# One written-out table of stages for a two-block transformer kernel: second sequence's projections and loads in the prologue, maxima rows issued by SyncE

**Profiler page.** How to read it: one execution, slowest core, us unless ns; L and a number is a source line. 1 busy time by engine, 2 the same in 40 slices (tenths; PEclk the granted TensorE clock), 3 DMA queues, 4 the chain that set the end, 5 groups by cost and what they waited for, 6 DMA issues and landing times.

```text
span 323.9 us, 4780 instructions
## 1 busy us (share of the span) xinstructions
PE 255.5 (79%) x1784; PEld 145.0 (45%) x1802; DVE 180.1 (56%) x390; ACT 147.5 (46%) x271; POOL 43.8 (14%) x54
## 2 busy tenths in 40 slices
PE   3779999799467889279989899887997766748676
PEld 2765657358012344134534444543643433436356
DVE  6643317658979758337889757983131533250331
ACT  1213241542005476236665577569386342724442
POOL 1200420806001072000100010020010012000120
PEclk9999999999758999969999999999899795776979
DMA  7999900037410015620030002000003000200000
GB/s 205 393 131 173 169 2 0 0 98 177 134 55 5 3 51 148 133 63 2 2 92 9 6 3 87 14 5 0 18 17 84 2 3 2 78 20 21 0 0 32
DMA packets 15456, 19.71 MB, mean 61 GB/s; under 512 B 3234, under 2 KB 13474, under 8 KB 14442
## 3 DMA queue, kind: packets, MB, share of 16 engines
q1 hardware_dynamic: 15014, 19.22, 23.8%
q10 hardware_dynamic: 420, 0.20, 0.2%
HBM read 16.19 MB, written 3.03 MB: 59 GB/s over the span
## 4 chain that ended last, share of the span: by engine, by line
PE 54%; DVE 25%; ACT 7%; DMA 7%; issue 5%; SPq 1%; POOL 0%; ACTq 0%; DVEq 0%; POOLq 0%
PE ps L1172 47%; DVE neg_max L1050 7%; DMA Qs<-max_rows 4%; DVE normed L863 4%; DVE neg_max L1059 3%; ACT region L766 3%; PE ps L1430 2%; PE ps L1200 2%; DVE routed L1007 1%; DVE stats L847 1%; DMA Qs<-q_scr 1%; DMA x_sb<-in_x 1%; ACT max_rows L752 1%; PE ps L1375 1%; DVE mean_var L850 1%
## 5 line engine op out<-in xcount | busy, mean ns | idle before, releaser
L766 ACT ACTIVATE region<-ps 128x512 f32<-128x512 f32 (+1 forms) x160 | 86.7, 595 | 51.7 <-PE ps L1172 51.2
L1050 DVE TENSOR_REDUCE neg_max<-ps 128x2 f32<-128x1024 f32 x64 | 77.4, 1222 | 27.1 <-PE ps L1172 26.1
L1172 PE MATMUL ps<-Qs,k_room 128*128 128x256 bf16 x256 | 42.3, 283 | 10.8 <-DMA Qs<-max_rows 7.2
L1172 PE MATMUL ps<-k_room,Qs 128*128 128x512 bf16 x111 | 38.7, 426 | 7.5 <-DVE neg_max L1050 4.9
L1172 PE MATMUL ps<-region,V 128*32 128x256 f32 x512 | 41.3, 401 | 0.8 <-DMA Qs<-q_scr 0.5
L582 POOL TENSOR_TENSOR rstd<-var_eps,minus_half 128x2 f32<-128x2 f32 (+1 forms) x12 | 9.7, 811 | 218.0 <-DVE var_eps L852 218.0
L1172 PEld LDWEIGHTS ps<-Qs,k_room 128*128 128x128 bf16 x256 | 22.3, 100 | 30.4 <-ACT region L766 15.9
L1172 PEld LDWEIGHTS ps<-region,V 128*32 128x32 f32 x512 | 10.6, 109 | 22.7 <-issue 20.2
L1059 DVE TENSOR_REDUCE neg_max<-ps 128x8 f32<-128x616 f32 x16 | 12.0, 792 | 13.4 <-PE ps L1172 13.3
L1172 PEld LDWEIGHTS ps<-k_room,Qs 128*128 128x128 bf16 x128 | 11.7, 102 | 17.0 <-DVE neg_max L1050 13.1
L752 ACT ACTIVATE max_rows<-ps 24x256 bf16<-24x256 bf16 (+1 forms) x12 | 4.5, 374 | 31.1 <-PE ps L1375 31.1
(11 more groups left out here) (159 smaller groups left out, 344.7 us busy)
## 6 DMA issues: line engine op xcount, KB each, us to landing
Qs<-q_scr SPq DMA_DIRECT2D x24, 192.0 KB
k_room<-k_scr SPq DMA_DIRECT2D x4, 576.0 KB
k_room<-in_pad SPq DMA_DIRECT2D x2, 896.0 KB
Qs<-in_pad SPq DMA_DIRECT2D x4, 448.0 KB
q_scr<-q_parts SPq DMA_DIRECT2D x8, 192.0 KB, 2.0
region<-in_w_hidden SPq DMA_DIRECT2D x1, 1344.0 KB, 7.3
w_attn<-in_w_attn SPq DMA_DIRECT2D x1, 896.0 KB, 10.5
k_scr<-k_parts SPq DMA_DIRECT2D x2, 384.0 KB, 2.4
```

Source lines behind the costliest of these rows:

```text
L766: nc.scalar.activation(probs[0:rows_, s % UNITS, j0:j0 + CT // 2, :], ps[0:rows_, EXP0 + e % 2, :].rearrange("p (j n) -> p j n", n=TU), AC ...
L1050: nc.vector.tensor_reduce(neg_max[:, b, t, h:h + MH], ps[:, bank:bank + MH, :], axis=AX, op=ALU.max, negate=True).then_inc(max_read, 1)
L1172: return nc.tensor.matmul(out, lhsT, rhs, start=start, stop=stop)
```

**Starting point.**

| what | value |
|---|---|
| median of 3 runs (lowest, highest) | 326.23 us (324.36, 326.57) |
| profiled execution: its own time, its span | 325.7 us, 323.9 us |
| granted PE clock, mean | 0.910 of full speed |
| busy: PE, DVE, ACT, POOL | 255.5, 180.1, 147.5, 43.8 us |
| DMA | 19.71 MB, 61 GB/s on average |

**Computes.**

```python
# block 0: attention to 77 context rows, a router over 3 experts, a gate
nx = layer_norm(x) * gamma + beta
evidence = softmax(nx @ Wq @ (ctx @ Wk).T / sqrt(128)) @ (ctx @ Wv)
combined = concat([nx, evidence, cond])
probs = softmax(combined @ router_W + router_b)              # 3 experts
expert_out = silu(combined @ e_w1 + e_b1) @ e_w2 + e_b2      # per expert, 256 hidden
g = sigmoid(silu(combined @ gate_w1 + gate_b1) @ gate_w2 + gate_b2)
x = x + g * (sum(expert_out * probs) @ out_w + out_b)
# block 1: modulated self-attention (16 heads of 8), cross-attention, MLP
shift1, scale1, gate1, shift2, scale2, gate2 = silu(cond) @ ada_w + ada_b
h = layer_norm(x) * (1 + scale1) + shift1
x = x + (mha(h @ wq, h @ wk, h @ wv) @ self_o_w + self_o_b) * gate1
h = layer_norm(x) * norm2_g + norm2_b
x = x + mha(h @ q_w, ctx @ kv_k, ctx @ kv_v) @ cross_o_w + cross_o_b
h = layer_norm(x) * (1 + scale2) + shift2
x = x + (gelu(h @ mlp_w1 + mlp_b1) @ mlp_w2 + mlp_b2) * gate2
```

**Modification.**

`plan` goes; a table ORDER has every stage by hand, and `stages_in` reads it. Some steps that were part of a stage get a place of their own: the bias sums of the experts (`expert_bias`), the folding of the gates (`fold`), `add_bias`, and on SP `send_keys`, `send_queries`, `load_keys`, `load_queries`, `load_cross` and `rows`. In words:

- `rows` issues the DMA of the maxima on SP, after ACT's copy; ACT issued it before.
- The first group is split and turned in two halves (self.0.0.0 and self.0.0.1, four heads each), and the first tiles' products begin with the first half's heads.
- `stats:1.1` to `values:1` stand between the first eleven maxima, before the first `exp`; 13 maxima stand before it instead of 12. The loads of sequence 1 stand between the row DMAs.
- `weights:2` (gates and output biases) moves ahead of `hidden:0.4`; the context keys and values become `weights:3`. ACT copies them, POOL splits the keys (`context_parts`); DVE did both.
- `add_bias` waits for the norm of the same rows, not for the residual.
- In the first block the first expert tile, the route and the evidence of sequence 1 change places; `expert` waits for the expert's hidden layers only.
- Later stages stand in other places, in the last units too: `project:self.3` before the norm of cross.1, the cross tiles by halves.

```diff
+ORDER = """
+scores:0 bias:0 scores_norm:0 scores_T:0 scores:1 evidence:0 bias:1 route:0 route_norm:0 hidden:0.0 scores_norm:1
+scores_T:1 hidden:0.1 hidden:0.2 hidden:0.3 weights:0 weights:1 weights:2 expert_bias:0 fold:0 hidden:0.4 hidden:0.5
+expert:0.0 hidden:0.6 evidence:1 gate:0 expert:0.1 route:1 expert:0.2 fold:1 expert:0.3 gated:0 hidden:1.0
+hidden:1.1 stats:1.0 route_norm:1 apply:1.0 hidden:1.2 hidden:1.3 norm_T:1.0 add_bias:self.1 keys:0 add_bias:self.0
+queries:0 send_keys:0 expert_bias:1 send_queries:0 load_keys:0.0 load_queries:0 load_queries:1 hidden:1.4 hidden:1.5
+weights:3 values:0 hidden:1.6 gate:1 expert:1.0 expert:1.1 expert:1.2 expert:1.3 gated:1 max:0 context_parts:0 max:1
+max:2 load_keys:0.1 max:3 max_split:self.0.0.0 max_T:self.0.0.0 stats:1.1 max:4 apply:1.1 max:5 rows:self.0.0.0
+max:6 norm_T:1.1 keys:1 max:7 queries:1 max:8 max_split:self.0.0.1 max:9 values:1 max:10 max_T:self.0.0.1 load_exp:0
+rows:self.0.0.1 send_keys:1 send_queries:1 load_keys:1.0 max:11 load_queries:2 max:12 exp:self.0.0.0.0 max:13
+exp:self.0.0.1.0 max:14 max:15 exp:self.0.0.2.0 weigh:self.0.0.0.0 exp:self.0.0.0.1 exp:self.0.0.3.0
+max_split:self.0.1 max:16 weigh:self.0.0.1.0 max_T:self.0.1 max:17 exp:self.0.0.1.1 rows:self.0.1 weigh:self.0.0.0.1
+max:18 weigh:self.0.0.2.0 exp:self.0.0.2.1 max:19 weigh:self.0.0.3.0 load_queries:3 exp:self.0.0.3.1 max:20
+exp:self.0.1.0.0 max:21 weigh:self.0.0.1.1 max:22 exp:self.0.1.0.1 weigh:self.0.0.2.1 max:23 weigh:self.0.0.3.1
+load_keys:1.1 keep:self.0.0 exp:self.0.1.1.0 max:24 weigh:self.0.1.0.0 add_bias:self.3 max:25 exp:self.0.1.1.1
+exp:self.0.1.2.0 add_bias:self.2 max_split:self.1.0 exp:self.0.1.2.1 max:26 max_T:self.1.0 exp:self.0.1.3.0
+weigh:self.0.1.0.1 max:27 rows:self.1.0 weigh:self.0.1.1.0 weigh:self.0.1.1.1 values_T:self.0.0 exp:self.0.1.3.1
+max:28 weigh:self.0.1.2.0 exp:self.1.0.0.0 max:29 weigh:self.0.1.2.1 exp:self.1.0.0.1 max:30 weigh:self.0.1.3.0
+exp:self.1.0.1.0 max:31 weigh:self.0.1.3.1 exp:self.1.0.1.1 keep:self.0.1 max_split:self.1.1 weigh:self.1.0.0.0
+max_T:self.1.1 max:32 values_T:self.0.1 rows:self.1.1 max:33 weigh:self.1.0.0.1 exp:self.1.0.2.0 heads_T:self.0
+max:34 weigh:self.1.0.1.0 exp:self.1.0.2.1 project:self.0 weigh:self.1.0.1.1 exp:self.1.0.3.0 stats:2.0 max:35
+exp:self.1.0.3.1 apply:2.0 max:36 exp:self.1.1.0.0 max:37 norm_T:2.0 exp:self.1.1.0.1 weigh:self.1.0.2.0
+weigh:self.1.0.2.1 query:0 max:38 weigh:self.1.0.3.0 max:39 exp:self.1.1.1.0 exp:self.1.1.1.1 load_cross:0
+add_bias:cross.0 max_split:self.2.0 weigh:self.1.0.3.1 keep:self.1.0 exp:self.1.1.2.0 max:40 max_T:self.2.0
+weigh:self.1.1.0.0 rows:self.2.0 max:41 max:42 weigh:self.1.1.0.1 exp:self.1.1.2.1 max:43 weigh:self.1.1.1.0
+exp:self.1.1.3.0 values_T:self.1.0 exp:self.1.1.3.1 weigh:self.1.1.1.1 max:44 weigh:self.1.1.2.0 exp:self.2.0.0.0
+cross_max:0.0 cross_max:0.1 cross_max:0.2 max:45 exp:self.2.0.0.1 cross_max:0.3 max_split:cross.0.0 exp:self.2.0.1.0
+weigh:self.1.1.2.1 weigh:self.1.1.3.0 max:46 exp:self.2.0.1.1 max:47 max_T:cross.0.0 max_split:self.2.1
+weigh:self.1.1.3.1 keep:self.1.1 exp:self.2.0.2.0 values_T:self.1.1 weigh:self.2.0.0.0 rows:cross.0.0 max:48
+max_T:self.2.1 max:49 weigh:self.2.0.0.1 heads_T:self.1 rows:self.2.1 exp:self.2.0.2.1 project:self.1
+exp:self.2.0.3.0 max:50 weigh:self.2.0.1.0 exp:self.2.0.3.1 exp:cross.0.0.0.0 stats:2.1 apply:2.1 weigh:self.2.0.1.1
+weigh:self.2.0.2.0 exp:cross.0.0.0.1 weigh:self.2.0.2.1 norm_T:2.1 max:51 add_bias:cross.1 exp:cross.0.1.0.0
+weigh:self.2.0.3.0 query:1 exp:cross.0.1.0.1 weigh:self.2.0.3.1 keep:self.2.0 exp:self.2.1.0.0 max:52
+weigh:cross.0.0.0.0 values_T:self.2.0 load_cross:1 exp:self.2.1.0.1 exp:self.2.1.1.0 max:53 weigh:cross.0.0.0.1
+keep:cross.0.0 max:54 exp:self.2.1.1.1 weigh:cross.0.1.0.0 values_T:cross.0.0 max:55 exp:self.2.1.2.0
+weigh:cross.0.1.0.1 max_split:self.3.0 keep:cross.0.1 max:56 weigh:self.2.1.0.0 max_T:self.3.0 rows:self.3.0
+cross_max:1.0 max:57 cross_max:1.1 values_T:cross.0.1 exp:self.2.1.2.1 cross_max:1.2 cross_max:1.3
+max_split:cross.1.0 exp:self.2.1.3.0 weigh:self.2.1.0.1 heads_T:cross.0 max:58 exp:self.2.1.3.1 weigh:self.2.1.1.0
+max_T:cross.1.0 exp:self.3.0.0.0 project:cross.0 stats:3.0 rows:cross.1.0 exp:self.3.0.0.1 weigh:self.2.1.1.1 max:59
+exp:self.3.0.1.0 apply:3.0 max:60 weigh:self.2.1.2.0 exp:self.3.0.1.1 norm_T:3.0 max:61 weigh:self.2.1.2.1
+exp:self.3.0.2.0 weigh:self.2.1.3.0 add_bias:mlp.0 max:62 max:63 max_split:self.3.1 weigh:self.2.1.3.1 mlp_up:0.0
+keep:self.2.1 mlp_up:0.1 weigh:self.3.0.0.0 max_T:self.3.1 exp:self.3.0.2.1 values_T:self.2.1 rows:self.3.1
+weigh:self.3.0.0.1 heads_T:self.2 exp:self.3.0.3.0 weigh:self.3.0.1.0 project:self.2 stats:2.2 weigh:self.3.0.1.1
+exp:self.3.0.3.1 weigh:self.3.0.2.0 exp:cross.1.1.0.0 apply:2.2 add_bias:cross.2 weigh:self.3.0.2.1 norm_T:2.2
+exp:cross.1.1.0.1 weigh:self.3.0.3.0 query:2 exp:cross.1.0.0.0 exp:cross.1.0.0.1 weigh:self.3.0.3.1 keep:self.3.0
+exp:self.3.1.0.0 mlp_down:0 exp:self.3.1.0.1 load_cross:2 weigh:cross.1.1.0.0 values_T:self.3.0 weigh:cross.1.1.0.1
+keep:cross.1.1 exp:self.3.1.1.0 weigh:cross.1.0.0.0 values_T:cross.1.1 exp:self.3.1.1.1 weigh:cross.1.0.0.1
+keep:cross.1.0 exp:self.3.1.2.0 weigh:self.3.1.0.0 exp:self.3.1.2.1 cross_max:2.0 cross_max:2.1 weigh:self.3.1.0.1
+values_T:cross.1.0 cross_max:2.2 exp:self.3.1.3.0 cross_max:2.3 heads_T:cross.1 weigh:self.3.1.1.0
+max_split:cross.2.0 weigh:self.3.1.1.1 exp:self.3.1.3.1 weigh:self.3.1.2.0 weigh:self.3.1.2.1 weigh:self.3.1.3.0
+max_T:cross.2.0 weigh:self.3.1.3.1 rows:cross.2.0 keep:self.3.1 project:cross.1 values_T:self.3.1 stats:3.1
+heads_T:self.3 exp:cross.2.1.0.0 apply:3.1 add_bias:mlp.1 project:self.3 stats:2.3 exp:cross.2.1.0.1 apply:2.3
+norm_T:3.1 weigh:cross.2.1.0.0 weigh:cross.2.1.0.1 norm_T:2.3 add_bias:cross.3 keep:cross.2.1 query:3 load_cross:3
+values_T:cross.2.1 exp:cross.2.0.0.0 weigh:cross.2.0.0.0 exp:cross.2.0.0.1 weigh:cross.2.0.0.1 keep:cross.2.0
+mlp_up:1.0 mlp_up:1.1 cross_max:3.0 cross_max:3.1 cross_max:3.2 cross_max:3.3 max_split:cross.3.0 values_T:cross.2.0
+max_T:cross.3.0 rows:cross.3.0 mlp_down:1 heads_T:cross.2 exp:cross.3.0.0.0 project:cross.2 exp:cross.3.0.0.1
+stats:3.2 apply:3.2 weigh:cross.3.0.0.0 weigh:cross.3.0.0.1 exp:cross.3.1.0.0 keep:cross.3.0 exp:cross.3.1.0.1
+values_T:cross.3.0 weigh:cross.3.1.0.0 weigh:cross.3.1.0.1 keep:cross.3.1 norm_T:3.2 values_T:cross.3.1
+heads_T:cross.3 project:cross.3 add_bias:mlp.2 stats:3.3 mlp_up:2.0 mlp_up:2.1 apply:3.3 add_bias:mlp.3 norm_T:3.3
+mlp_up:3.0 mlp_up:3.1 mlp_down:2 mlp_down:3
+"""
...
-        def plan():
...
+        def stages_in(order):
+
+            stages, tiles = [], []
+            for word in order.split():
+                name, fields = word.split(":")
+                at = tuple(int(f) if f.isdigit() else f for f in fields.split("."))
+                if name == "exp" and at[0:4] not in tiles:
+                    tiles.append(at[0:4])
+                if name in ("exp", "weigh"):
+                    at = (tiles.index(at[0:4]), at[4])
+                elif name in ("cross_max", "expert", "hidden", "stats", "apply", "norm_T", "mlp_up", "load_keys"):
+                    at = tuple(at)
+                elif len(at) == 1:
+                    at = at[0]
+                stages.append((name, at))
+            return stages, tiles, list(dict.fromkeys(t[0:3] for t in tiles))
+
+        STAGES, TILES, GROUPS = stages_in(ORDER)
 
...
+        def split_heads(kind, u, g, *half):
+
+            if kind == "cross":
+                return 0, NH
+            return (g * HG + half[0] * CT, CT) if half else (g * HG, HG)
...
-            def restack_self(b):
-                units = (2 * b, 2 * b + 1)
+            def send_keys(b):
                 sp.wait_ge(k_split, b + 1)
                 sp.dma_start(k_scr[b].rearrange("i p n -> p i n"), k_parts[:, :, :]).then_inc(k_out, 16)
+
+            def send_queries(b):
+                units = (2 * b, 2 * b + 1)
                 sp.wait_ge(q_split, Q_SPLITS[("queries", b)] + 1)
                 for u in units:
                     sp.dma_start(q_scr[u].rearrange("i p n -> p i n"),
                                  q_parts[:, :, u % 2 * TU:(u % 2 + 1) * TU]).then_inc(q_out, 16)
-                sp.wait_ge(k_out, 16 * (b + 1))
-                k_rows(b, 0)
-                sp.wait_ge(q_out, 16 * Q_WRITES[("queries", b)])
-                q_rows(units[0], units[0])
-                k_rows(b, 1)
-                q_rows(units[1], units[1])
+
+            def load_keys(b, half):
+
+                if half == 0:
+                    sp.wait_ge(k_out, 16 * (b + 1))
+                k_rows(b, half)
+
+            def load_queries(u):
+
+                if u % 2 == 0:
+                    sp.wait_ge(q_out, 16 * Q_WRITES[("queries", u // 2)])
+                q_rows(u, u)
 
             def restack_cross(u):
                 sp.wait_ge(q_split, Q_SPLITS[("query", u)] + 1)
```

(48 more changed lines are left out.)

275 lines of the change are left out of this document (79 added, 196 removed).

**After the run.** The kernel now needs 3.9% less time.

The changed kernel takes **313.35 us** as a median of 4 runs (312.46 to 314.60); the kernel before, run beside it, 326.40 (324.36 to 328.19). The ratio is **0.9605, 95% interval 0.9536 to 0.9673**: faster by 4%. The forecast was 312, within 302 to 321. The profiled execution spans 310.9 us where that of before spanned 323.9: 13.0 less.

What follows compares the result with a forecast made beforehand. It found no engine busy throughout: a chain of waits, 54% through TensorE, with a hole at 132 to 139.25 us. -6.2 - 1.5 - 2.5 - 4.1 = -14.3 from 325.7 gave 311.4, 312 as a median, range 302 to 321.

Steps and rivals of the forecast that it cites:

- Part 1: Prologue up to 85 us: the shorter norm and the cost of moved products taken together as 0, with -2 to +2.
- Part 2: Up to the first score products: they come at 105.5 instead of 99.47 us, 6.0 later (3 to 10).
- (c): Rival: projections stay at the lower clock through the maxima, DVE waits for each, loads go out later; 318 us, chance 0.12.
- Part 3: First score products to the hole's end: 27.6 us, ending at 133.1 instead of 139.25, -6.2 us with part 2.
- low clock behind the hole: After TensorE's idle stretch of 132 to 139.25 us: its lower clock there goes, over some two slots, -1.5 us.
- Part 4: The middle, 139.25 to 262 us: fewer small TensorE waits, ACT's lost DMA issue counted at nothing; -2.5 us.
- Part 5: The last unit, after 262 us: norm starts 2 us earlier, two norms 1.05 us shorter each; -4.1 us.
- (b): Rival: the hole only moves, rows of self.0.1 wait the full 10 us behind loads; 320 us, chance 0.14.
- (e): Rival: slower, maxima rows stand behind a bulk load wherever one is issued shortly before; about 331 us at five waits, chance 0.06.

Runs made afterwards that it cites:

- u2: The changed kernel with GpSimd's bias sums waiting for the new x again, as before, and not for the norm that reads it: 321.34 us.
- a4: The changed kernel with 42 extra unused products spread over TensorE's idle time from 82 to 102 us: 311.40 us.
- u3: The changed kernel with sequence 1's keys and queries loaded in one piece ahead of the rows of self.0.1 on SP's queue: 322.36 us.
- u5: The changed kernel with sequence 1's norm, projections, sends and loads put back into the loop between the score products, as before: 321.31 us.
- u6: The changed kernel with the old order from the first products of self.1.0 to the last copy of values (self.3.1): 315.63 us.
- u1: The changed kernel with the rows of maxima issued by ACT as before, SP's list otherwise the same: 320.29 us.
- u7: The changed kernel with rows issued by ACT, SP still waiting for the copied maxima at each rows place before its loads: 314.86 us.

**Why the prediction was right, step by step.**

**Part 1, prologue, 0 (-2 to +2): right, by two things that cancel.** Norm 1.0 starts at 61.47 instead of 58.62, 2.85 us later, where I had 1 to 2 for the moved products, and it is 2.69 shorter, as forecast. The first maximum comes 0.74 us earlier, which is less than this stretch varies among the runs (83.6 to 87.1). I had put the shorter norm down to the table's order. u2, which keeps that order, shows that the new wait makes it: without the wait the norm takes 3.84 us and the first maximum comes at 89.08.

**Part 2, first score products, +6.0: too small by 3.1.** They stand at 108.62, not 105.5. The step that failed is "I take 3, since DVE has up to one maximum queued at each": DVE waited for the projections at their doubled length, 2.81 and 2.27, together 5.1 for the 3. a4 measures the low clock's part, 3.25 us. The mechanism is that of rival (c), inside the bounds of 3 to 10 that I gave. At the full level the sum, counted from the first maximum, is off by 0.8 us (21.5 us in a4 against 20.7). There the casts beside POOL, which I had at 0.17 each, are 1.7 longer, and DVE's waits are 2.29 in place of my 3.

**Part 3, to self.1.0, -6.2: measured -2.3.** All but 0.7 of the difference is part 2's. My 27.6 us from the first products to self.1.0's became 28.3. The 2 us of waiting for self.0.1 did not come, but the slots took 2.7 more than my 24.6 and 1 for transposes. The lower clock at their start is not what made them longer: a4, at 1.00, takes 13.06 + 15.00 where the changed kernel takes 13.09 + 15.00. PE is busy for 26.52 of the 28.40, so it is mostly PE's own work, and the 1.54 that I read between two maxima was too short a slot. u3 and u5 show the cause that I gave: loads issued just ahead of rows bring the waits back. The 1.5 for low clock behind the hole is 1.8 in u5.

**Part 4, the middle, -2.5: too small by 3.7; this is the step that failed most.** By the table's marks the middle lost 8.0 us. 1.8 is the clock behind the hole (u5), part 3's term. 3.0 is the order (u6), and the 2.2 of the earlier trace rows are in it, as forecast. 3.2 is ACT's issuing (u1, u7). I had written that I count this "at nothing since ACT is busy 76.4 of 122.75". The sum is 1.8 + 3.0 + 3.2 = 8.0; that they add without overlap is my reading, since no run undid two at once.

**Part 5, the last unit, -4.1: measured -2.5 in this execution.** The norm starts 1.7 earlier (forecast 2) and is 1.05 shorter, twice, as forecast. What I left out is the table load, 1.28, and PE's clock: 0.71 here against 0.75 before. With the load, 1.7 + 2.1 - 1.3 gives the 2.5, but no run takes out the load alone, and in a stretch that varies by more than 2 us one execution's sum can come out by chance. Over the eight last units of the same program the mean is 58.5, which is 3.4 less than the one profile of before.

**The rivals.** (b) is what u3 does, (e) what rows behind loads cost: in the change's table the loads stand behind the rows, so neither came about. (c) came about in part 2 alone, and the loads were not late for it. The 312 was right because -2.3, -8.2 (from the products; 8.0 by the table's marks) and -2.5 make -13.0 where the working had -6.2, -4.0 and -4.1. The direction and the cause of the hole's end were understood; that the total came so close is luck, since 3.9 and 1.6 too much on two terms met 4.2 too little on the third.

**What to carry to other kernels.**

A tiny transfer that everything waits for has to be issued ahead of the bulk loads; a queue of its own does not save it (9.9 against 11.3 us here), and of the two ways of keeping that order that ran here, issuing both from one queue cost less than issuing from two with a wait (u7). Count a DMA issue on the engine whose next instruction TensorE wants, however idle that engine is on average: eight of 0.73 us made 3.2 us here. And price work that is moved into a stretch at the clock that this stretch will have: here TensorE had waited for VectorE, each projection of keys and queries took 2.05 us and more instead of 1.1, and 42 products that compute nothing, put into those waits, gave 3.25 us back.

**What the runs showed of the hardware that was not expected.**

- The same last unit ran with its clock low for different lengths: the stretch took 55.9 to 59.4 us in seven profiles of an unchanged program, and 53.9 and 54.5 in the two whose waits were filled and whose table load stood earlier.
- A cast of 128x8 on VectorE took 0.84 to 1.01 us beside GpSimd's 128x512 tensor_tensor, and 0.17 without it; the tensor_tensor of 128x8 between the two casts took 0.17.
- A norm of four tiles on VectorE took 3.84 us when it started 0.02 us behind GpSimd's instruction, and 1.11 when it started ahead of it.
- A transfer of 12 KB on an otherwise empty queue needed 9.9 us until its reader ran, with 1.7 MB issued on another queue between 107.15 and 112.1 (six times 192 KB and 576 KB). Its first packet moved 6.3 us after the issue and its 24 data packets took 2.8 us; with no load beside it, at 110.03 in the kernel before, these were 1.4 and 0.3 us.
